# Moving vector work of a four-layer block to Pool and ScalarE, with a new first stage and a new order

## The edit

- First stage: one load fewer (the tables come with the second piece of `first`), so the lengths are loaded earlier, and they are used as integers without a cast; the mask is subtracted with the opposite sign and the exponential takes the shift as its bias and sums its own row; the mixed values of both groups are made in one step in another PSUM tile.
- Normalisation: a third, constant group in the statistics brings in the epsilon, so that Pool has one operation and not two.
- Routing weights: one-hots, weights and their sum go from VectorE to Pool.
- The output bias `bo` is added on Pool; it was on VectorE.
- Keys of attention layers 1 and 2: ScalarE adds the bias out of PSUM, Pool the special rows; VectorE did both in one operation. Keys of layer 0 stay.
- Queries: half on ScalarE, half on VectorE.
- Denominator and output products are separate steps, and the reciprocal is a step ahead of the division.
- Gated layer: silu reads the gate out of PSUM without a copy; `down` is computed with tokens on the partitions, and the copy and transpose behind it are gone.
- The b2 rows are loaded ahead of expert parts 1 to 3. Costs and urgencies are new, and so is the order on each engine.

```diff
-        vpe = {k: sb(f"vpe_{k}", [P, G]) for k in stats}
             def root(kind, n, cols):
                 pool.wait_ge(s[f"{kind}_var"], n + 1)
-                pool.tensor_scalar(vpe[kind][:, cols], mv[kind][:, cols, 1], LN_EPS, None, ALU.add).then_inc(s[f"{kind}_vpe"], 1)
-                pool.wait_ge(s[f"{kind}_vpe"], n + 1)
-                pool.tensor_tensor(rstd[kind][:, cols], vpe[kind][:, cols], half[:, cols], ALU.pow).then_inc(s[f"{kind}_rstd"], 1)
+                pool.tensor_tensor(rstd[kind][:, cols], mv[kind][:, cols, 1], half[:, cols], ALU.pow).then_inc(s[f"{kind}_rstd"], 1)
...
+            def keys(w):                                    # pool, w = 1, 2
+                for n in range(2):
+                    pool.wait_ge(s["k_biased"], 2 * (w - 1) + n + 1)
+                    for j in range(2 * n, 2 * n + 2):
+                        cols = slice(j * GK, (j + 1) * GK)
+                        last = pool.tensor_tensor(keys_of[w][:, cols], keys_of[w][:, cols], keyrows[:, 0:GK], ALU.add)
+                last.then_inc(s["k_done"], 1)
+            def heads_bias(w, g):                           # pool
+                pool.tensor_tensor(tok(x, g), tok(x, g), head_w(w, "bo"), ALU.add).then_inc(s["bias_added"], 1)
+            def weights(i, g):                              # pool
+                pool.wait_ge(s["index_ready"], f + 1)
+                pool.tensor_copy(ixf[:, :], ix[:, 0:2])
+                pool.wait_ge(s["gate_ready"], f + 1)
+                pool.tensor_scalar(w1[:, :], th[:, :], part, part, ALU.mult, ALU.add)
+                if i == 1:
+                    pool.tensor_scalar(comb[g][:, n_e:n_e + 1], ths[:, :], part, part, ALU.mult, ALU.add)
+                pool.tensor_scalar(w2[:, :], th[:, :], -part, part, ALU.mult, ALU.add).then_inc(s["weights_ready"], 1)
+                pool.wait_ge(s["weights_ready"], f + 1)
+                pool.tensor_scalar(oh1[:, 0:n_e], pos, ixf[:, 0:1], w1[:, 0:1], ALU.is_equal, ALU.mult)
+                pool.tensor_scalar(oh2[:, 0:n_e], pos, ixf[:, 1:2], w2[:, 0:1], ALU.is_equal, ALU.mult).then_inc(s["one_hots_ready"], 1)
+                pool.wait_ge(s["one_hots_ready"], f + 1)
+                pool.tensor_tensor(comb[g][:, 0:n_e], oh1[:, 0:n_e], oh2[:, 0:n_e], ALU.add).then_inc(s["comb_ready"], 1)
...
+            def queries(w, g):                              # scalar: the first half
+                for j in range(2):
+                    last = act.activation(q[:, j * P:(j + 1) * P], psS[:, 0, j * P:(j + 1) * P], ACT.Identity, bias=q_bias[w][:, g, j:j + 1])
+            def keys(w, n):                                 # scalar, w = 1, 2
+                for j in range(2 * n, 2 * n + 2):
+                    last = act.activation(keys_of[w][:, j * GK:(j + 1) * GK], ps_keys(j), ACT.Identity, bias=k_bias[w][:, j:j + 1])
...
-                link(dve.tensor_copy(lens[:, :], lens_i[:, :]))
-                link(dve.scalar_tensor_tensor(w_hi[:, :], pt, WINDOW, lens[:, :], ALU.add, ALU.min))
+                link(dve.scalar_tensor_tensor(w_hi[:, :], pt, WINDOW, lens_i[:, :], ALU.add, ALU.min))
...
-                link(dve.scalar_tensor_tensor(align[:, cols], outside[:, cols], -MASKED, ps_win[g][:, 0:KEYS], ALU.mult, ALU.add))
-                link(dve.reduce_max(top[:, g:g + 1], align[:, cols], AX_X))
-                dve.tensor_scalar(align[:, cols], align[:, cols], top[:, g:g + 1], None, ALU.subtract).then_inc(s["window_shifted"], 1)
+                link(dve.scalar_tensor_tensor(align[:, cols], outside[:, cols], MASKED, ps_win[g][:, 0:KEYS], ALU.mult, ALU.subtract))
+                dve.tensor_reduce(top[:, g:g + 1], align[:, cols], AX_X, ALU.min).then_inc(s["window_shifted"], 1)
...
-                act.activation(align[:, cols], align[:, cols], ACT.Exp).then_inc(s["window_exp"], 1)
+                act.activation(align[:, cols], align[:, cols], ACT.Exp, bias=top[:, g:g + 1], scale=-1.0, accum_out=den[:, g:g + 1]).then_inc(s["window_exp"], 1)
...
-                copy_out(gated_h[:, c * 2 * P:(c + 1) * 2 * P], psH[:, c % 2, 0:2 * P], "gates_ready")
+                dve.scalar_tensor_tensor(gated_h[:, cols], silu[:, (n % 2) * 2 * P:(n % 2 + 1) * 2 * P], 1.0, psH[:, c % 2, 0:2 * P],
+                                         ALU.add, ALU.mult).then_inc(s["up_ready"], 1)
...
-                    last = mm(ps_y, gated_chunk("dnT", m), gated_h[:, m * P:(m + 1) * P], start=m == 0, stop=m == CH1 - 1)
+                    last = mm(ps_y, gated_h[:, m * P:(m + 1) * P], gated_chunk("dnT", m), start=m == 0, stop=m == CH1 - 1)
...
-                copy_out(downT[:, :], ps_y, "downT_ready")
-                pe.transpose(ps_down_turned, downT[:, :], ident).then_inc(s["down_turned_ps"], 1)
```

More of the change, by code:

```diff
@@ L81, in steps @@
     arrive = {}
-    for name, at in (("start", 0.9), ("x", 3.2), ("first", 5.15), ("tables", 5.2), ("wc", 6.3), ("keyrows", 6.3), ("heads0", 9.9), ("moe0", 13.7), ("small", 14.3),
-                     ("moe1", 17.4), ("moe2", 20.5), ("moe3", 23.6), ("wq0", 24.5), ("heads1", 26.0), ("heads2", 27.6), ("gated", 35.5), ("wq1", 36.5), ("wq2", 37.3), ("moeB", 50.5)):
+    for name, at in (("start", 0.9), ("x", 3.1), ("first", 5.1), ("wc", 6.3), ("lens", 5.0), ("keyrows", 6.5), ("heads0", 9.4), ("moe0", 12.9), ("small", 13.5), ("b2", 14.5),
+                     ("moe1", 16.5), ("moe2", 19.7), ("moe3", 23.0), ("wq0", 24.2), ("heads1", 25.5), ("heads2", 27.6), ("gated", 35.9), ("wq1", 36.5), ("wq2", 37.5), ("moeB", 50.5)):
         arrive[name] = add("dma " + name, "arrive", name, cost=at)
-    tables = add("vector", "window_tables", cost=0.5, after=[arrive["tables"]])
-    distance = add("pool", "window_gauss", cost=1.2, after=[arrive["tables"], ("pool", "window_root", G - 1)])
+    tables = add("vector", "window_tables", cost=0.34, after=[arrive["first"], arrive["lens"]], rank=0)
+    distance = add("pool", "window_gauss", cost=1.25, after=[arrive["first"], ("pool", "window_root", G - 1)])
     gauss = add("scalar", "window_gauss", cost=0.3, after=[distance])
@@ L131, in keys_and_values @@
             last = add("tensor", "keys", w, n, cost=0.845, after=[arrive[f"heads{w}"], arrive["first"], last], rank=3)
-            k_done[w, n] = add("vector", "keys", w, n, cost=0.76, after=[last, arrive["keyrows"], kb[w]], rank=4)
-        last = add("tensor", "values", w, cost=0.66, after=[turn, arrive[f"heads{w}"], arrive["first"], last], rank=4)
+            if w:
+                k_read[w, n] = add("scalar", "keys", w, n, cost=0.7, after=[last, kb[w]], rank=4)
+            else:
+                k_done[w, n] = k_read[w, n] = add("vector", "keys", w, n, cost=0.76, after=[last, arrive["keyrows"], kb[w]], rank=4)
+        if w:
+            k_done[w, 0] = k_done[w, 1] = add("pool", "keys", w, cost=2.5, after=[k_read[w, 0], k_read[w, 1]], rank=4)
+        last = add("tensor", "values", w, cost=0.66, after=[turn, wvc, arrive[f"heads{w}"], arrive["first"], last], rank=4)
         v_done[w] = add("vector", "values", w, cost=0.73, after=[last], rank=5)
@@ L140, in attention @@
         stats = add("vector", "heads_stats", *a, cost=0.43, after=[x_done[g]], rank=0)
-        root = add("pool", "heads_root", *a, cost=0.88, after=[stats])
+        root = add("pool", "heads_root", *a, cost=0.6, after=[stats])
         ap = add("vector", "heads_apply", *a, cost=0.27, after=[root], rank=0)
-        bo = add("vector", "heads_bias", *a, cost=0.32, after=[ap], rank=1)
+        bo = add("pool", "heads_bias", *a, cost=0.43, after=[ap], rank=4)
         fr = add("tensor", "heads_front", *a, cost=0.11, after=[ap, chain["project"]], rank=0)
         fc = add("scalar", "heads_front", *a, cost=0.27, after=[fr], rank=0)
-        qu = add("tensor", "queries", *a, cost=0.893, after=[fc, arrive[f"wq{w}"], v_done[w], chain["v"]], rank=0)
-        q = add("vector", "queries", *a, cost=0.75, after=[qu, qb], rank=0)
-        mm = add("tensor", "maxima", *a, cost=1, after=[q, k_done[w, 0], k_done[w, 1], chain["k"]], rank=0)
+        qu = [add("tensor", "queries", *a, n, cost=0.447, after=[fc, arrive[f"wq{w}"], v_done[w], chain["v"]], rank=0) for n in range(2)]
+        q = [add("scalar", "queries", *a, cost=0.5, after=[qu[0], qb], rank=0), add("vector", "queries", *a, cost=0.36, after=[qu[1], qb], rank=0)]
+        mm = add("tensor", "maxima", *a, cost=1, after=q + [k_done[w, 0], k_done[w, 1], chain["k"]], rank=0)
         scored = [add("vector", "maxima", *a, n, cost=1.08, after=[mm], rank=0) for n in range(2)]
@@ L162, in attention @@
             keys_and_values(w + 1, x_done[g])
-            chain["k"], chain["v"] = k_done[w + 1, 1], v_done[w + 1]
+            chain["k"], chain["v"] = k_read[w + 1, 1], v_done[w + 1]
     def front(i, g):
@@ L174, in front @@
         ga = add("scalar", "gate", *a, cost=0.11, after=[ro], rank=1)
-        oh = add("vector", "one_hot", *a, cost=0.79, after=[ro], rank=2)
-        we = add("vector", "weights", *a, cost=0.69, after=[ga, oh], rank=2)
```

(66 more changed lines are left out.)

435 lines of the change are left out of this document (216 added, 219 removed).

## The computation

```python
x = x + _L0_xcond_ref(ctx, _layernorm(x), lens, pt, W_a, W_c)     # window attention: scores, mask, softmax, gauss, tanh
x = x + _L0_ffn_ref(_layernorm(x), ...)    # 8 experts of 128->512->128, top 2 of 8, GELU, then a layernorm
x = x + _L1_xcond_ref(_layernorm(x), ctx, ctx, tau, delta, ...)   # 16 heads of 8, softmax(scale*(q.k*tau+delta)), output bias bo
x = x + _L1_ffn_ref(_layernorm(x), ...)    # gated: 16 experts of 64, top 2, and a shared unit of 256: silu(g)*u, down
x = x + _L2_xcond_ref(...)                 # as L1
x = x + _L2_ffn_ref(_layernorm(x), ...)    # 8 experts, top 2, ReLU
x = x + _L3_xcond_ref(...)                 # as L1
x = x + _L3_ffn_ref(_layernorm(x), ...)    # 8 experts, top 2, GELU, no biases
```

## The kernel as it stood

| | before |
|---|---|
| median of 3 runs | 185.3 us (184.75 to 185.31) |
| profiled execution | 184.9 us, span 183.1 us on the slowest core |
| PE busy | 171.9 us, 94% |
| PE weight loads busy | 160.5 us, 88% |
| DVE busy | 105.0 us, 57% |
| ACT busy | 84.6 us, 46% |
| POOL busy | 21.1 us, 12% |
| granted TensorE clock | 0.99 to 1.00 on all cores |
| HBM read | 18.55 MB, nearly all of it in the first half |

### Profiler output for the unedited kernel

One profiled execution on the slowest core, in us unless ns is written; L12 is line 12 of the kernel. 1 busy time (PEld: TensorE's weight loads), 2 busy tenths in 40 slices (PEclk: granted clock), 3 DMA queues, 4 the chain that ended last, 5 costly groups with the idle time before them and its releaser, 6 DMA issues.

```text
span 183.1 us, 4972 instructions; the slowest of 8 cores (181.0 to 183.1 us)
## 1 busy us (share of the span) xinstructions
PE 171.9 (94%) x1920; PEld 160.5 (88%) x1920; DVE 105.0 (57%) x355; ACT 84.6 (46%) x230; POOL 21.1 (12%) x60
## 2 busy tenths in 40 slices
PE   7697999999999998998999999999999899999993
PEld 7595999899898887887899999998998899989992
DVE  3777632656538997579867854454735574345111
ACT  2252566553985443134502456663566515733230
POOL 8602100020003100030003000110001100010000
PEclk9999999999999999999999999999999999999999
DMA  5899999999300995000000000000000000000000
GB/s 122 245 296 344 317 327 354 342 340 345 118 4 0 344 331 247 4 2 0 4 0 4 2 4 4 0 0 4 2 4 0 0 4 0 4 2 14 4 0 14
DMA packets 3655, 18.99 MB, mean 104 GB/s; under 512 B 672, under 2 KB 1840, under 8 KB 2736
## 3 DMA queue, kind: packets, MB, share of 16 engines
q1 hardware_dynamic: 3200, 18.29, 30.3%
q10 hardware_dynamic: 432, 0.39, 0.9%
HBM read 18.55 MB, written 0.13 MB: 102 GB/s over the span
## 4 chain that ended last, share of the span: by engine, by line
PE 76%; DVE 14%; issue 3%; DMA 2%; ACT 2%; POOL 1%; SPq 0%; POOLq 0%; DVEq 0%; ACTq 0%
PE psY L1130 27%; PE psH L1130 27%; PE psS L1130 18%; DMA lens_i<-in_lens 2%; DVE m_pad L994 2%; PE psM L1130 1%; DVE keys_of L957 1%; DVE x L1073 1%; ACT hT L840 1%; DVE gated_h L1095 1%; DVE gated_h L1102 1%; DVE q L988 1%; PE psM L1277 1%; PE psS L1232 1%; POOL rstd_heads L691 1%
## 5 line engine op out<-in xcount | busy, mean ns | idle before, releaser
L840 ACT ACTIVATE hT<-psH,small 128x128 f32<-128x128 f32 x128 | 36.7, 370 | 27.0 <-PE psH L1130 24.8
L1130 PE MATMUL psY<-moeA,hT 128*128 128x128 f32 x256 | 35.6, 280 | 1.2 <-DVE x L1073 0.6
L1130 PE MATMUL psH<-xnT,moeA 128*128 128x128 f32 x256 | 34.9, 277 | 0.4 <-ACT xnT L757 0.4
L1130 PEld LDWEIGHTS psY<-moeA,hT 128*128 128x128 f32 x256 | 31.4, 192 | 3.0 <-ACT hT L840 0.8
L1130 PEld LDWEIGHTS psH<-xnT,moeA 128*128 128x128 f32 x256 | 31.6, 192 | 1.0 <-ACT xnT L757 0.6
L1073 DVE SCALAR_TENSOR_TENSOR x<-psY,comb,x 128x128 f32<-128x128 f32 x32 | 11.2, 350 | 23.2 <-PE psY L1130 22.7
L1130 PE MATMUL psY<-moeB,hT 128*128 128x128 f32 x128 | 18.1, 279 | 0.5 <-DVE x L1073 0.5
L836 ACT ACTIVATE hT<-psH 128x512 f32<-128x512 f32 x16 | 9.5, 597 | 18.8 <-PE psH L1130 15.2
L1130 PE MATMUL psH<-xnT,moeB 128*128 128x128 f32 x128 | 17.7, 277 | 0.0
L1130 PEld LDWEIGHTS psY<-moeB,hT 128*128 128x128 f32 x128 | 15.9, 191 | 1.2 <-ACT hT L840 0.5
L1130 PEld LDWEIGHTS psH<-xnT,moeB 128*128 128x128 f32 x128 | 15.9, 192 | 0.2
(11 more groups left out here) (169 smaller groups left out, 253.5 us busy)
## 6 DMA issues: line engine op xcount, KB each, us to landing
moeA<-in_moe SPq DMA_DIRECT2D x4, 1024.0 KB, 12.7
moeB<-in_moe SPq DMA_DIRECT2D x1, 4096.0 KB, 34.1
moeA<-in_moe SPq DMA_DIRECT2D x1, 4096.0 KB, 16.1
gated_w<-in_gated SPq DMA_DIRECT2D x1, 1920.0 KB, 25.0
heads<-in_heads SPq DMA_DIRECT2D x3, 516.0 KB, 16.8
heads<-in_heads SPq DMA_DIRECT2D x3, 256.0 KB, 24.8
sel<-in_sel SPq DMA_DIRECT2D x1, 640.0 KB, 19.8
small<-in_small SPq DMA_DIRECT2D x1, 188.5 KB, 9.2
```

What stands on the lines that cost most here:

```text
L840: last = act.activation(dst[:, cols], bank[:, cols], ACT.Relu if i == 2 else ACT.Gelu, bias=b1)
L1130: return pe.matmul(o, l, r, start=start, stop=stop)
```

## Timing with the edit

Change in run time: -3.2%.

| | before | after |
|---|---|---|
| median | 185.05 us (184.75 to 185.31) | 179.24 us (178.62 to 182.38) |
| ratio, 95% interval | | 0.9675 (0.9636 to 0.9714) |
| profiled execution, spans of the 8 cores | 181.0 to 183.1 us | 178.96 us, spans 176.1 to 177.2 us |
| mean granted clock of the cores | 0.989 to 1.000, under 0.995 on five | 0.999 or 1.000 on all |

What follows compares the result with a forecast made beforehand. The prediction took TensorE to bound the kernel, with time to win only where it idles or runs fillers. Its terms, 1.4 + 2.5 + 0.4 = 4.3 us off 185.3, gave 181.0 us, range 178.8 to 183.6.

Steps and rivals of the forecast that it cites:

- The first stage: Everything TensorE does before its first expert product, lasting 18.30 us with 14.45 us of TensorE: 1.4 us saved.
- The root: Each normalisation's root loses one Pool step of 0.22 us; 0.3 us of saving counted in the first stage.
- The small steps: In the first stage, shift and align each lose one small VectorE step per group: 0.5 us saved.
- The cast: Conversion of the lengths in the first stage, 0.56 us, removed; with the lengths' earlier landing 0.6 us saved.
- The gated stretch: From 55.6 to 69.5 and 79.2 to 87.4 us VectorE sets the pace; taking work off it saves 2.5 us.
- its output: The gated layer's output without copy and transpose: about 0.4 us saved.
- Elsewhere: Outside the first stage and the gated layer: no saving counted.
- The routing weights on Pool: Six small operations near 0.22 us each, about as long as the VectorE steps replaced, mostly hidden behind hidden-layer products.
- The forecast's way to a slower kernel: Pool weights delay eight routings' first accumulations by half a microsecond, gaps open in the full stretch: 187 us; slower 0.08.

## Review

### Why the time fell by 5.8 us and not by 4.3

**The main cause is the first stage (all that TensorE does ahead of its first expert product), with the one-step root.** The kernel before with the whole first stage of after and epsilon brought in through the statistics, and nothing else changed, took 180.14 us against 184.51: 4.4 us off. The full change takes off 5.8. In both, TensorE's first expert product starts 3.0 us earlier on average (17.30, 14.31 and 14.30 us), and nothing behind gives that back. That TensorE is full behind the first stage and passes an early start on to the end was the ground of the forecast, and it held: in the kernel before, in that with only the order of the first stage changed and in that with more fillers, the experts start at 17.3, 18.1 and 17.0 us, and from there to the end it takes 164.7 to 164.8 us in each.

**The total came nearer than its terms, and that is luck.** The forecast had 1.4 us in the first stage, 2.9 in the gated layer and nothing elsewhere. On the average of the cores 3.0 came in the first stage, nothing in the gated layer (0.3 us lost) and 2.8 elsewhere. Too little at one place and too much at another set each other off, and so the time lies inside the range.

**The first stage was put at 1.4 us and gave 3.0 to 3.2.** The step that failed is the size of this term, and within it three prices.
- The root was put at 0.3 us. With the epsilon step put back into the kernel after, and the zeroing moved out of the way, the stage is 0.9 us longer; on one core that had the step with the zeroing left in its place and undisturbed, 0.7. A root is waited for twice in a row here: by the windows, and again by the first experts.
- The clock wasn't in the sum. Before, five of eight cores fell to a granted clock of 0.50, or 1.2 GHz, for some 3 us in this stage, behind a gap of TensorE of 1.6 to 2.0 us between two transposes. With five more fillers in that gap, none fell; the kernel took 184.22 us against 184.87, which is 0.3 us of the average start and 0.7 of the slowest core's. From the second of the transposes to the first expert product the cores then took 9.1 us, and 9.6 on average before. So the clock is a small part of the gain, 0.3 to 0.5 us, and at the edge of what this measurement resolves. The Trainium skill, page "TensorE: Matmul & The Clock Gate", section "What's actually happening", has the same two levels, 1.2 and 2.4 GHz, and puts the lower one behind idleness; the five falls to 0.50 behind the gap agree.
- The small steps were put at 0.5 us. On core 1, which kept its clock, the stretch from the first mask's subtraction to the end of the second division by the row's sum takes 3.25 us before (9.03 to 12.28) and 2.18 after (8.28 to 10.46): 1.1 us. In all, the lighter operations and loads have what is left of the 3.0 us, some 1.6 to 2.0 by subtraction; no run took them one by one. It isn't the order: with the order alone the kernel took 186.42 us against 184.51, and on the two cores that kept their clock the experts started 0.15 us earlier.

**The cast was misread.** It was priced at its 0.56 us on core 2. In the same execution it takes 0.18 us on core 1, where it starts before Pool's first gauss operation and not behind it; the operation after it waits there instead:

```profile
5.90 0.18 DVE L907 CAST lens<-lens_i 128x2 f32<-128x2 int32 x1 [0.55 <-DMA lens_i<-in_lens]
6.03 0.59 POOL L699 TENSOR_TENSOR gauss<-first 128x240 f32<-128x240 f32 x1
6.12 0.51 DVE L908 TENSOR_SCALAR w_lo<-first 128x2 f32<-128x2 f32 x1
```

So most of the 0.56 us is a wait beside Pool's neighbour of 0.59 us, and not work. The Trainium skill, page "SBUF — State Buffer", section "Who interferes with whom", says that VectorE and Pool share one pair of ports under an exclusive lock, which copies, casts and TENSOR_SCALAR of VectorE can take in their fast modes. This trace agrees: 0.17 or 0.18 us alone, 0.51 and 0.56 beside Pool.

**The gated stretch was put at 2.5 us, and 0.4 more for its output, and by itself gave nothing.** From its first product to the second group's transpose it takes 19.56 us before and 19.77 after. Eight products that stood ahead of it before lie inside it after, some 0.9 us at 0.11 us each, so it is fairer to take it together with the stretch from the first expert product: 60.9 us before and 59.3 after on average, 1.5 us, for 4.5 us less work of VectorE (37.1 to 32.7 on core 1). The step that failed is the reading of VectorE's busy share (12.69 of 13.90 us) as the limit. The traces point to the chain of the second group's attention instead. TensorE runs 16 fillers in the 2 us ahead of that transpose before, and 12 in the 3 us ahead of it after, so it waits for the chain there; and from the start of the group's normalised input to the end of its scores it takes 10.1 us in both kernels (61.67 to 71.75, and 57.33 to 67.45 us). Here is the part of it in the kernel after whose steps the change left as they were:

```profile
61.03 1.17 PE L1168 MATMUL psS<-keys_of,q 13*128 13x120 f32 x32
...
62.34 2.22 DVE L1047 TENSOR_REDUCE m_pad<-psS 128x8 f32<-128x960 f32 x2
...
64.92 0.27 PE L1275 MATMUL psS<-first,m_pad 128*128 128x128 f32 x1
...
65.23 0.75 DVE L1053 TENSOR_TENSOR q_shift<-q,psS 128x256 f32<-128x256 f32 x2
```

These steps follow one on another, and the 0.84 us operations taken off VectorE weren't among them. VectorE's load isn't without weight for this chain, though: with the four pieces of work put back on VectorE in the kernel after, it took 11.9 us on the two cores that kept their clock, and the stretch 22.05. No run relieved VectorE in the order of the kernel before, so how much the relief is worth in this stretch isn't shown.

**Elsewhere nothing was counted, and 2.8 us came.** On the average of the cores 1.8 us came between the first expert product and the gated layer, 0.8 in the two layers behind it and 0.2 at the end. Two sources can be told apart.
- The root. With the epsilon step back in the kernel after, it takes 2.6 us more from the first expert product to the end: 0.5 to the gated layer, 1.0 in it, 0.9 in the two layers behind, 0.3 at the end. Left out in the order of before, it gained 1.1 us: nothing to the gated layer, 0.2 in it, 0.6 and 0.4 behind. It is waited for in normalisations all through the kernel, not only in the first stage. It had been priced by its own 0.22 us and counted at nothing behind the first stage; with its handover it costs 3.0 to 3.5 us over all in the kernel after.
- The 1.8 us ahead of the gated layer. The kernel before with the first stage and the root of after takes 41.3 us there, as before, and the kernel after 39.5. So they come from the rest of the change: some 0.9 are the eight products that now stand behind, and TensorE idles for 0.3 us where it idled for 0.8, with two fillers fewer. Which piece of the rest does it, no run shows.

**What the relief of VectorE gives by itself stays open.** The full change and the kernel with first stage and root alone differ by 0.9675 to 0.9741, about 1.2 us; the intervals just overlap, but the spans don't (176.1 to 177.2 us, and 177.5 to 178.4). These hold the relief, the gated layer's form, the split of denominator and output, and the new order together. The four pieces of work put back on VectorE in the kernel after gave 189.58 us, worse than the kernel before, so they can't be undone alone in an order laid out without them.

**The routing weights on Pool** were said to take about as long as before. From the index search to the finished weights the first routing takes 1.54 us before (21.11 to 22.65) and 2.03 after (17.16 to 19.19), since the two one-hots with two scalars each take 0.40 us there and not 0.22. The forecast's way to a slower kernel was a routing that comes half a microsecond later and opens gaps in the full stretch. The half microsecond came, but no gaps: TensorE's whole wait for `comb` in the kernel after is 0.2 us, and 0.4 us for its turned copy.

### What to carry to other kernels

Price a step on a chain that repeats (a root in each normalisation) with its handover and by every turn that waits for it, even where TensorE looks full: 0.22 us of Pool work cost 3.0 to 3.5 us in the kernel after, and 1.1 us behind the first stage in the order of the kernel before. Before a length is taken from a row, look at the same instruction on another core: a VectorE operation on 128x2 elements that read 0.56 us beside Pool's 0.59 was such a wait, and took 0.18 where it started before its neighbour. When a stretch seems to gain or lose, count its products first: work may only have crossed its border. When a small edit costs far more than its size, look for two long instructions that now start together and for TensorE's clock behind the gap, and undo that meeting before pricing the edit.

### What the runs showed that had not been expected

- The length of one operation hung on hundredths of a microsecond. A mask of VectorE of 0.28 to 0.31 us took 2.80 us when it started within 0.02 us of Pool's zeroing of three memsets (2.73 us): as long as all three. Started 0.04 us behind it, on four cores of the kernel with the order alone, it took 0.98 us, about one of the three.
- The kernel after lies near this edge. Its second mask starts at 7.20 to 7.96 us, the zeroing at 7.66 to 9.00, at the nearest 0.28 us behind the mask on the same core; with the epsilon step back they met on seven of eight cores, and the time was 187.00 us instead of the 182.27 with the zeroing out of the way. In one of the four executions of the kernel after, a single core has 180.6 us at a clock of 0.991 and the others 176.1 to 177.1; whether that was such a meeting isn't shown.
- The clock fell after quite short gaps: 1.6 to 2.0 us on five of eight cores before, 2.1 to 3.0 us on six with the order alone. It stayed at one half for 3 us, and for 6 on the worst cores. The gap alone doesn't tell: with the order alone, gaps of 1.6 and 1.8 us on the two other cores were followed by no fall.
- The clock column doesn't show every slow stretch. Before, core 2 shows 1.00 all through, but eight fillers at 10.64 us take 1.91 us; on core 1 eight take 1.06 us:

```profile
10.64 1.91 PE L1130 MATMUL psH<-still 128*128 128x128 f32 x8
```

This core was the slowest of the profiled execution, at 183.1 us. A core whose column reads 1.00 can so be the one that sets the time.
